# Expert gate and up products as three fp32r products of high and low parts

### What is the reference?

```python
x = x + 0.5 * ffn(layernorm(x))      # mixture of experts, first time
x = x + mixer(layernorm(x))
x = x + 0.5 * ffn(layernorm(x))      # mixture of experts, second time

# ffn, T = 8192 tokens, E = 64 experts, top 8, at most 128 rows per expert
probs = softmax(x @ gate_w.T); topk_p, topk_i = top_k(probs, 8); topk_p /= sum(topk_p)
dispatch[e, slot] = x[token]                             # [64, 128, 512]
g = silu(einsum('ech,eih->eci', dispatch, w_gate))       # 512 -> 384
u = einsum('ech,eih->eci', dispatch, w_up)
y = einsum('eci,ehi->ech', g * u, w_down)                # 384 -> 512
out[token] += y[e, slot] * topk_p
```

### What does the change do?

Gate and up no longer multiply fp32 tiles. ScalarE copies each expert's gate and up weights to an fp32r tile (the high part), and VectorE subtracts that from the original to make a second fp32r tile (the low part). The transposed rows are split in the same way. Each fp32 product becomes three fp32r products: high by high, high by low, low by high. The row normalisation moves from VectorE to ScalarE, for which the routing tables now keep minus mean times reciprocal deviation instead of the mean. The parts are made an expert ahead of their use, in one buffer in stage a and two in stage b; a slot of the gate and up weights is free again when the low part is made. Down stays in fp32.

```diff
@@ -778,10 +778,12 @@
         zero = sb("zero", [P, 1], F32)
         mark = sb("mark", [P, 2 * RING], F32)
         XN = [sb(f"xn{k}", [P, D], F32) for k in range(2)]
-        XT = [sb(f"xt{k}", [P, KD, P], F32) for k in range(2)]
+        xt_hi = sb("xt_hi", [P, KD, P], F32R)
+        xt_lo = sb("xt_lo", [P, KD, P], F32R)
+        W_hi, W_lo = ([sb(f"w_{name}{k}", [P, 2 * GU], F32R) for k in range(SPLIT)] for name in ("hi", "lo"))
         act_g = [sb(f"act_g{k}", [P, IN], F32) for k in range(2)]
         gu = [sb(f"gu{k}", [P, IN], F32) for k in range(2)]
-        guT = [sb(f"guT{k}", [P, KI, P], F32) for k in range(2)]
+        guT = sb("guT", [P, KI, P], F32)
         result = [sb(f"result{k}", [P, D], F32) for k in range(2)]
         x_ps = psum("x", D)
         gate_ps = psum("gate", IN)
@@ -789,7 +791,7 @@
         gu_ps = psum("gu", IN)
         down_ps = [psum(f"down{k}", D) for k in range(2)]
 
-        gate_in, up_in, down_in = ring.landed
+        down_in = ring.landed[2]
         zeroed = sem("zeroed")
         held = sem("held")
         indexed = sem("indexed")
@@ -799,7 +801,10 @@
         added = sem("added")
         xn_made = sem("xn_made")
         x_turned = sem("x_turned")
+        xt_hi_made = sem("xt_hi_made")
         xt_made = sem("xt_made")
+        w_hi_made = [sem(f"w_hi_made{part}") for part in range(2)]
+        w_made = [sem(f"w_made{part}") for part in range(2)]
         gate_done = sem("gate_done")
         up_done = sem("up_done")
         act_made = sem("act_made")
@@ -820,6 +825,9 @@
 
             return known(e) and e >= E
 
+        def columns(part):
+            return slice(part * GU, (part + 1) * GU)
+
         @block.sync
         def _(sp):
             def body(i, k, e):
@@ -827,7 +835,7 @@
 
                 if known(i) and i == 0:
                     return
-                for part, done in enumerate((gate_done, up_done, down_done)):
+                for part, done in enumerate((*w_made, down_done)):
                     sp.wait_ge(done, e - RING + 1)
                     ring.load(sp, e, k, part)
             each(sp, body)
@@ -875,12 +883,18 @@
 
         @block.vector
         def _(dve):
-            def norm(i, e, k):
-                dve.wait_ge(rows_in[k], i * 16 + 16)
-                wait(dve, x_turned, e - 1)
-                dve.wait_ge(tab_in[k], i * 16 + 16)
-                dve.tensor_scalar(XN[k % 2][:, :], XG[k][:, :], tab[k][:, E:E + 1],
-                                  tab[k][:, E + 1:E + 2], ALU.subtract, ALU.mult).then_inc(xn_made, 1)
+            def low_w(e, k, part):
+                at = columns(part)
+                dve.wait_ge(w_hi_made[part], e + 1)
+                dve.tensor_tensor(W_lo[k % SPLIT][:, at], W[k % RING][:, at], W_hi[k % SPLIT][:, at],
+                                  ALU.subtract)\
+                   .then_inc(w_made[part], 1)
+
+            def low_xt(e):
+                dve.wait_ge(xt_hi_made, e + 1)
+                dve.tensor_tensor(xt_lo[:, :, :].rearrange("p k c -> p (k c)"), x_ps[:, :],
+                                  xt_hi[:, :, :].rearrange("p k c -> p (k c)"), ALU.subtract)\
+                   .then_inc(xt_made, 1)
 
             def mul(e, k):
                 dve.wait_ge(act_made, e + 1)
@@ -888,15 +902,22 @@
                 dve.tensor_tensor(gu[k % 2][:, :], act_g[k % 2][:, :], up_ps[:, :], ALU.mult)\
                    .then_inc(gu_made, 1)
 
-            norm(0, 0, 0)
-            norm(0, 1, 1)
+            low_w(0, 0, 0)
+            low_w(0, 0, 1)
+            low_xt(0)
             mul(0, 0)
+            low_w(1, 1, 0)
+            low_xt(1)
+            low_w(1, 1, 1)
 
             def body(i, k, e):
                 if not beyond(e + 2):
-                    norm(i + (k + 2) // RING, e + 2, (k + 2) % RING)
+                    low_w(e + 2, k + 2, 0)
+                    low_xt(e + 2)
                 if not beyond(e + 1):
                     mul(e + 1, k + 1)
+                if not beyond(e + 2):
+                    low_w(e + 2, k + 2, 1)
                 dve.wait_ge(down_done, e + 1)
                 wait(dve, added, (e - 1) * 16)
                 dve.tensor_scalar(result[k % 2][:, :], down_ps[k % 2][:, :],
@@ -905,27 +926,53 @@
 
         @block.scalar
         def _(act):
-            def copy_xt(e, k):
+            def norm(i, e, k):
+                act.wait_ge(rows_in[k % RING], i * 16 + 16)
+                act.wait_ge(tab_in[k % RING], i * 16 + 16)
+                wait(act, x_turned, e - 1)
+                tab_k = tab[k % RING]
+                act.activation(XN[k % 2][:, :], XG[k % RING][:, :], ACT.Identity, bias=tab_k[:, E:E + 1],
+                               scale=tab_k[:, E + 1:E + 2]).then_inc(xn_made, 1)
+
+            def high_w(i, e, k, part):
+                at = columns(part)
+                act.wait_ge(ring.landed[part][k % RING], i * 16 + 16)
+                wait(act, (gate_done, up_done)[part], e - SPLIT + 1)
+                act.activation(W_hi[k % SPLIT][:, at], W[k % RING][:, at], ACT.Copy)\
+                   .then_inc(w_hi_made[part], 1)
+
+            def high_xt(e):
                 act.wait_ge(x_turned, e + 1)
-                act.activation(XT[k % 2][:, :, :].rearrange("p k c -> p (k c)"), x_ps[:, :], ACT.Copy)\
-                   .then_inc(xt_made, 1)
+                act.activation(xt_hi[:, :, :].rearrange("p k c -> p (k c)"), x_ps[:, :], ACT.Copy)\
+                   .then_inc(xt_hi_made, 1)
 
             def silu(e, k):
                 act.wait_ge(gate_done, e + 1)
                 act.activation(act_g[k % 2][:, :], gate_ps[:, :], ACT.Silu).then_inc(act_made, 1)
 
-            copy_xt(0, 0)
+            high_w(0, 0, 0, 0)
+            high_w(0, 0, 0, 1)
+            norm(0, 0, 0)
+            high_xt(0)
+            norm(0, 1, 1)
             silu(0, 0)
-            copy_xt(1, 1)
+            high_w(0, 1, 1, 0)
+            high_xt(1)
+            high_w(0, 1, 1, 1)
 
             def body(i, k, e):
+                later = (i + (k + 2) // RING, e + 2, k + 2)
+                if not beyond(e + 2):
+                    norm(*later)
                 if not beyond(e + 1):
                     silu(e + 1, k + 1)
                 act.wait_ge(gu_turned, e + 1)
-                act.activation(guT[k % 2][:, :, :].rearrange("p k c -> p (k c)"), gu_ps[:, :], ACT.Copy)\
+                act.activation(guT[:, :, :].rearrange("p k c -> p (k c)"), gu_ps[:, :], ACT.Copy)\
                    .then_inc(guT_made, 1)
                 if not beyond(e + 2):
-                    copy_xt(e + 2, k)
+                    high_w(*later, 0)
+                    high_xt(e + 2)
+                    high_w(*later, 1)
             each(act, body)
 
         @block.tensor
@@ -938,39 +985,39 @@
                 mm.then_inc(x_turned, 1)
 
             def project(bank, k, part):
-                w = W[k % RING]
                 for c in range(KD):
-                    at = part * GU + c * IN
-                    mm = pe.matmul(bank[:, :], XT[k % 2][:, c, :], w[:, at:at + IN],
-                                   start=(c == 0), stop=(c == KD - 1))
+                    at = slice(part * GU + c * IN, part * GU + (c + 1) * IN)
+                    high, low = W_hi[k % SPLIT][:, at], W_lo[k % SPLIT][:, at]
+                    pe.matmul(bank[:, :], xt_hi[:, c, :], high, start=c == 0, stop=False)
+                    pe.matmul(bank[:, :], xt_hi[:, c, :], low, start=False, stop=False)
+                    mm = pe.matmul(bank[:, :], xt_lo[:, c, :], high, start=False, stop=c == KD - 1)
                 return mm
 
-            def gate(i, e, k):
-                pe.wait_ge(gate_in[k % RING], i * 16 + 16)
+            def gate(e, k):
+                pe.wait_ge(w_made[0], e + 1)
                 pe.wait_ge(xt_made, e + 1)
                 wait(pe, act_made, e)
                 project(gate_ps, k, 0).then_inc(gate_done, 1)
 
-            def up(i, e, k):
-
-                pe.wait_ge(up_in[k % RING], i * 16 + 16)
+            def up(e, k):
+                pe.wait_ge(w_made[1], e + 1)
                 project(up_ps, k, 1).then_inc(up_done, 1)
 
             turn_x(0, 0)
-            gate(0, 0, 0)
-            up(0, 0, 0)
+            gate(0, 0)
+            up(0, 0)
             turn_x(1, 1)
 
             def body(i, k, e):
                 if not beyond(e + 1):
-                    gate(i + (k + 1) // RING, e + 1, k + 1)
+                    gate(e + 1, k + 1)
                 pe.wait_ge(gu_made, e + 1)
                 for c in range(KI):
                     mm = pe.transpose(gu_ps[:, c * P:(c + 1) * P], gu[k % 2][:, c * P:(c + 1) * P],
                                       ident[:, :])
                 mm.then_inc(gu_turned, 1)
                 if not beyond(e + 1):
-                    up(i + (k + 1) // RING, e + 1, k + 1)
+                    up(e + 1, k + 1)
                 if not beyond(e + 2):
                     turn_x(e + 2, k)
                 pe.wait_ge(guT_made, e + 1)
```

(19 more changed lines are left out.)

### Where does the old version spend its time?

How to read it: one execution, slowest core, us unless ns; L and a number is a source line. 1 busy time by engine, 2 the same in 40 slices (tenths; PEclk the granted TensorE clock), 3 DMA queues, 4 the chain that set the end, 5 groups by cost and what they waited for, 6 DMA issues and landing times. The chain is left out here.

```text
span 2892.2 us, 35921 instructions
## 1 busy us (share of the span) xinstructions
PE 2646.9 (92%) x11266; PEld 1867.4 (65%) x11266; DVE 1455.9 (50%) x3275; ACT 1162.9 (40%) x1987; POOL 839.7 (29%) x1204
## 2 busy tenths in 40 slices
PE   8958999999968999999999999999998499999997
PEld 7945555555546777777777777777776355555554
DVE  6834222222236677876777867768876312222221
ACT  5631111111135666665665756656654011111111
POOL 2103444454412121111221121221121144454453
PEclk9857999999989999999999999999999599999999
DMA  7847999999920111110111100111100589999996
GB/s 236 264 125 275 331 330 332 321 337 336 309 59 15 44 48 46 48 47 2 47 47 46 47 33 16 47 48 46 48 34 4 205 272 335 335 336 333 326 337 172
DMA packets 145653, 478.47 MB, mean 165 GB/s; under 512 B 32648, under 2 KB 32904, under 8 KB 145176
## 3 DMA queue, kind: packets, MB, share of 16 engines
q1 hardware_dynamic: 102556, 368.16, 35.7%
q0 software_dynamic: 43008, 109.34, 14.6%
HBM read 401.65 MB, written 92.57 MB: 171 GB/s over the span
## 5 line engine op out<-in xcount | busy, mean ns | idle before, releaser
L1534 PE MATMUL c_chunk<-c_xt_hi,w_in_hi 128*128 128x512 f32 x1024 | 415.9, 406 | 6.4 <-ACT c_temp L1431 4.6
L1535 PE MATMUL c_chunk<-c_xt_lo,w_in_hi 128*128 128x512 f32 x1024 | 408.3, 399 | 0.0
L1536 PE MATMUL c_chunk<-c_xt_hi,w_in_lo 128*128 128x512 f32 x1024 | 407.9, 398 | 0.0
L1522 POOL TENSOR_TENSOR c_gated<-c_gated,c_silu_z 128x512 f32<-128x512 f32 x128 | 166.6, 1302 | 550.7 <-ACT c_silu_z L1446 550.3
L1222 DVE SCALAR_TENSOR_TENSOR c_temp<-c_xs,c_taps,c_temp 128x512 f32<-128x512 f32 x384 | 287.3, 748 | 41.3 <-ACT c_temp L1431 30.4
L1534 PEld LDWEIGHTS c_chunk<-c_xt_hi,w_in_hi 128*128 128x128 f32 x1024 | 195.1, 191 | 54.1 <-ACT c_temp L1431 7.0
L1536 PEld LDWEIGHTS c_chunk<-c_xt_hi,w_in_lo 128*128 128x128 f32 x1024 | 194.6, 190 | 48.0
L1535 PEld LDWEIGHTS c_chunk<-c_xt_lo,w_in_hi 128*128 128x128 f32 x1024 | 195.2, 191 | 44.3
L62 POOL TENSOR_TENSOR c_rstd<-c_mv,minus_half 128x4 f32<-128x4 f32 x32 | 40.2, 1257 | 616.4 <-DVE c_neg_mean L1281 592.4
L1576 PE MATMUL c_out<-c_w_out_hi,c_half_hi 128*128 128x512 f32 x512 | 206.9, 404 | 13.0 <-ACT c_half_hi L1367 13.0
L1577 PE MATMUL c_out<-c_w_out_lo,c_half_hi 128*128 128x512 f32 x512 | 201.9, 394 | 0.0
(11 more groups left out here) (209 smaller groups left out, 5165.1 us busy)
## 6 DMA issues: line engine op xcount, KB each, us to landing
ma_w<-moe_w SPq DMA_DIRECT2D x192, 768.0 KB, 7.3
mb_w<-moe_w SPq DMA_DIRECT2D x192, 768.0 KB, 7.2
r_x<-x SPq DMA_DIRECT2D x16, 1024.0 KB, 5.4
x<-x SPq DMA_DIRECT2D x16, 1024.0 KB, 6.5
c_x<-x SPq DMA_DIRECT2D x16, 1024.0 KB, 5.5
x<-c_x POOLq DMA_DIRECT2D x16, 1024.0 KB, 4.8
out<-c_x POOLq DMA_DIRECT2D x16, 1024.0 KB, 6.9
w_stage<-w_in SPq DMA_DIRECT2D x16, 256.0 KB, 5.5
```

The costliest lines, as they stand in the source:

```text
L1522: pool.tensor_tensor(gated[:, m, :], gated[:, m, :], silu_z[m % 2][:, :], ALU.mult)\
L1534: pe.matmul(bank, a[0], b[0], start=start, stop=False)
L1535: pe.matmul(bank, a[0], b[1], start=False, stop=False)
L1536: return pe.matmul(bank, a[1], b[0], start=False, stop=stop)
```

### How long did it take before?

| what | value |
|---|---|
| time, median of 3 runs | 2897.04 us (2892.52 to 2897.64) |
| profiled execution: time, span | 2893.76 us, 2892.2 us |
| mean granted TensorE clock | 0.95 of full speed |
| busy: TensorE, VectorE, ScalarE, GpSimd | 2646.9, 1455.9, 1162.9, 839.7 us |
| expert stage b, 2480 to 2560 us: TensorE, VectorE, ScalarE, GpSimd busy | 79.18, 17.63, 13.22, 38.87 of 80 us |
| granted clock, DMA share and rate there | 1.00, 1.00, 331 GB/s |
| the mixer, 1200 to 1280 us: DMA share and rate | 0.13, 43 GB/s |

### What was expected?

The prediction took TensorE and the DMA engines to be both full in the expert stages, with only TensorE relieved. From 2897 us it took 26 (queue) and 20 (tail), giving 2851, say 2850 us, range 2775 to 2900 us.

### Did it help?

The kernel now needs 10.0% more time.

The changed kernel takes 3180.73 us (median of 4 runs, 3178.02 to 3194.37) where the kernel before takes 2895.73 us in the same comparison: ratio 1.1001, 95% interval 1.0973 to 1.1028. It is 285 us slower.

The account below looks back on a forecast made before the run.

Parts of the forecast that it names:

- The added copies and subtractions should stay off the path: Expert stages, ScalarE and VectorE, busy about a fifth: work made one expert ahead was to cost no time.
- TensorE's side: Gate and up products: twelve fp32r products take 2.1 us, not 2.57; about 0.9 us per expert, 115 us if unhindered.
- The forecast's way to a slower kernel: Gate and up: loads into the array set the pace, 0.23 us per product, about 2946 us; chance of slower 0.17.
- the full DMA engines would swallow the gain: Expert stages: queues full at 72.9% + 27.4%, no byte saved, so most of TensorE's 115 us is lost to waiting.
- the 26 us from a better filled queue: DMA queues in the expert stages: slightly better filling was to save 0.2 us per expert, 26 us in all.
- the 20 us from a shorter tail: End of each expert stage: what follows the last weight load was to shrink about 10 us, 20 us for both.
- The row of waits: Profile row where GpSimd waited 55 times for a scatter-add to land, read as a chain of scatter-adds on DMA's side.

### Why was the prediction wrong?

**Main cause.** Each expert now needs two subtractions of its weights on VectorE, 1.76 us each. They lie in a round that the kernel already had: the gather of an expert's rows and table, its norm, the result of the expert two before it (which every engine's fixed order puts behind that norm), the scatter of that result, the next gather on GpSimd. The round serves two experts. In the turns read it took 17.2 us before, with 2.4 us of waiting for a scatter in it, and takes 23.2 us after the change: from the gather's landing to the result 7.5 us in place of 4.3, on GpSimd up to the next table gather 6.4 in place of 4.9, in that gather 8.3 in place of 5.5. The mean step from one expert to the next went from 8.8 to 11.1 us, which over both stages is the whole 285 us. With the subtractions cut to 16 of 1536 columns, and everything else of the change in place, the kernel took 2923.17 us; with all the work in place and the gathers issued one expert earlier, so that three experts share a round, it took 2964.4 us. The changed kernel took 3180.73 us, the kernel before about 2899 us beside these runs.

**"The added copies and subtractions should stay off the path" - the step that failed.** They were judged by busy share (VectorE 17.6 of 80 us before, about 36 after), and by that they fit. They count by their place instead. In VectorE's program a result stands behind the subtractions for a later expert, and the first of these waited, over ScalarE, for a gather that is issued behind the scatter of an earlier result. The second way in is GpSimd: its small copies and its gather issues run up to 1.6 us longer when a subtraction runs beside them (a copy 2.32 in place of 0.77 us). The order alone is not the whole of it. With the subtractions cut to 16 columns, 258 us came back over 64 rounds, 4.0 us each; of that the turns read show 1.6 us between the norm and the result and 1.6 us on GpSimd, and the gathers land faster too (the table in 4.9 in place of 7.0 us). Moving the result ahead of one subtraction gained nothing clear (3172.28 us), while GpSimd's copies and marks grew longer. The exact shares stay open, as they are read from single turns.

**TensorE's side was right.** The forecast was 2.1 us for the twelve fp32r products of 384 columns; at full clock they take 2.19 us, where four fp32 products took 2.57. The forecast's way to a slower kernel, in which the weight loads set the pace and the products cost more, did not occur. But the saving of 0.8 us per expert became idle time, and the clock fell: behind a pause of 5.47 us the granted clock was 0.50 in the transposes (the lower of its two levels, 1.2 of 2.4 GHz), and the down product took 4.62 in place of 2.74 us; over the stage the granted clock went from 1.00 to between 0.87 and 0.90. The fp32r products do not lower it by themselves: the kernel with subtractions of 16 columns has the same products and a granted clock of 0.96.

**That the full DMA engines would swallow the gain was not what happened.** The changed kernel never came to that limit: its DMA engines were 78.5% busy in the second expert stage, where they had been full before. TensorE did come to wait for gathered rows, as forecast, but because the round had become longer, and no engine waited for a weight load in the 600 us read. With the subtractions cut to 16 columns the DMA engines were at 0.91 to 0.97 and the kernel at 2919 to 2923 us, still not faster than before. So the 26 us from a better filled queue did not show in any of these kernels, nor did the 20 us from a shorter tail: from the issue of the last weight load to the end of the program it was 42.8 us before, 45.1 in the changed kernel and 39.8 with the subtractions of 16 columns, where 10 us less were forecast.

**The row of waits was read for one chain alone.** GpSimd's 55 waits for a landing scatter were taken as the chain that matters. Behind it stood a second round with about two microseconds to spare in 17, and the forecast did not walk it. The way to the slow side that was named, weight loads setting TensorE's pace, was another one.

**The norm's move to ScalarE costs nothing by itself.** Alone, in the kernel before, it took 2891.26 us, ratio 0.9977 with 1 just inside the interval. Together with the rest of the change it does cost something: with the norm put back on VectorE the changed kernel took 3114.53 us, 66 us less, but still far above the kernel before.

### What carries over to other kernels?

Before work is added to an engine that looks idle, walk every closed round (gather, use, result, scatter, the next gather) and ask how much of its time is free; here two subtractions of 1.76 us per expert, on an engine with half its time free, were worth 258 us. A fetch that is issued behind a result in program order is only as early as that result: gathering one expert further ahead shares the round among more experts, and here it returned 216 of 285 us. When several engines all wait for each other and none is full, look for the round first, not for the costliest instruction.

### What did the runs show of the hardware?

Small GpSimd instructions run longer beside an elementwise VectorE instruction with both inputs in SBUF (128x1536, 1.76 us). In the changed kernel a 128x1 copy on GpSimd took 2.32 us beside such a subtraction (0.77 alone); the subtractions themselves took 1.75 to 1.81 us throughout stage b. The longest issue of an indirect gather was 2.60 us where the kernel before had none over 1.19 us. With the subtraction cut to 16 columns the means are back (copy 0.77, table gather 0.97 us). The Trainium skill, page "SBUF — State Buffer", section "Who interferes with whom", says that "a DVE instruction with two SBUF inputs contends with a GpSimd instruction that reads SBUF". For the copies, which read SBUF, the trace agrees (2.32 beside 0.77 us). The page also tells of a probe in which a VectorE `tensor_tensor` did not hold up a DMA, and infers that the making of descriptors needs only the other, writing side. There the measurement here differs: the issue of the row gather grew too, from 1.01 to 1.59 us on average with the norm put back on VectorE in the changed kernel.

Fp32r products of 128x128 by 128x384 started 0.17 to 0.18 us apart in the changed kernel, with a recorded weight load of 0.19 us beside each that did not slow them. In the mixer of the kernel before, products of 512 columns started 0.23 us apart, so here the time went with the columns.
